# A GRU followed by conditioned attention on one core: q and k made inside the recurrence, x and residuals handled in pairs of steps, the last tile in halves, and the next scores issued first

**Trace summary.** How to read it: one execution, slowest core, us unless ns; L and a number is a source line. 1 busy time by engine, 2 the same in 40 slices (tenths; PEclk the granted TensorE clock), 3 DMA queues, 4 the chain that set the end, 5 groups by cost and what they waited for, 6 DMA issues and landing times.

```text
span 162.6 us, 9185 instructions
## 1 busy us (share of the span) xinstructions
PE 126.3 (78%) x3928; PEld 97.9 (60%) x3928; DVE 116.0 (71%) x448; ACT 72.0 (44%) x263; POOL 49.7 (31%) x85
## 2 busy tenths in 40 slices
PE   5987655588878768687787878779999768997862
PEld 2446544487757556576665767568888546765631
DVE  2154629757888888888888887847743819999971
ACT  0302312124334232333433333029999999789420
POOL 6600009971280741302213024400043222443111
PEclk9999999779999999999999999999999987999999
DMA  1998970001000011000110001270000000011111
GB/s 30 263 235 178 216 159 6 4 6 43 21 2 0 2 32 33 0 2 0 30 37 0 0 0 31 60 238 0 2 0 0 4 0 4 15 53 36 46 55 65
DMA packets 13260, 7.76 MB, mean 48 GB/s; under 512 B 9912, under 2 KB 12216, under 8 KB 13240
## 3 DMA queue, kind: packets, MB, share of 16 engines
q1 hardware_dynamic: 12824, 6.69, 16.9%
q10 hardware_dynamic: 416, 0.81, 1.9%
HBM read 5.39 MB, written 2.10 MB: 46 GB/s over the span
## 4 chain that ended last, share of the span: by engine, by line
DVE 48%; ACT 16%; issue 14%; PE 13%; DMA 4%; ACTq 2%; DVEq 1%
DVE u_sb L564 6%; ACT vblk L410 6%; DVE H L567 5%; DVE bank L559 4%; DMA Whh<-in_L_cond_W_hh_dram 4%; ACT n_sb L387 4%; DVE rh L557 4%; DVE X L501 4%; DVE y L515 3%; PE bank L686 3%; DVE y L512 3%; PE psS L686 3%; DVE sm L626 3%; DVE mx L622 2%; DVE xT L492 2%
## 5 line engine op out<-in xcount | busy, mean ns | idle before, releaser
L379 ACT ACTIVATE r_sb<-bank 128x64 f32<-128x64 f32 x32 | 7.1, 223 | 48.6 <-PE bank L686 48.6
L686 PE MATMUL bank<-Whh,hT 128*32 128x64 f32 x512 | 14.1, 227 | 16.2 <-DVE hT L570 14.6
L686 PE MATMUL psS<-Wih,xT 128*32 128x64 f32 x1024 | 21.2, 222 | 4.0 <-issue 4.0
L686 PEld LDWEIGHTS bank<-Whh,hT 128*32 128x32 f32 x512 | 9.0, 111 | 20.2 <-DVE hT L570 19.1
L686 PE MATMUL psS<-Whh,hT 128*32 128x64 f32 x1024 | 20.9, 223 | 0.0
L686 PEld LDWEIGHTS psS<-Wih,xT 128*32 128x32 f32 x1024 | 17.4, 112 | 4.4 <-issue 4.4
L324 POOL TENSOR_TENSOR rms<-ms,half 128x4 f32<-128x4 f32 x8 | 8.2, 1027 | 37.7 <-DVE ms L505 37.7
L686 PEld LDWEIGHTS psS<-Whh,hT 128*32 128x32 f32 x1024 | 17.4, 113 | 0.0
L333 POOL TENSOR_TENSOR qkn<-qk,qkr 128x512 f32<-128x512 f32 x8 | 8.4, 1058 | 25.9 <-ACT qkr L403 20.9
L686 PE MATMUL bank<-Wih,xT 128*32 128x64 f32 x512 | 14.2, 228 | 1.0 <-issue 0.9
L564 DVE SCALAR_TENSOR_TENSOR u_sb<-z_sb,n_sb 128x64 f32<-128x64 f32 x32 | 10.9, 342 | 4.8 <-ACT n_sb L387 4.3
(11 more groups left out here) (113 smaller groups left out, 288.6 us busy)
## 6 DMA issues: line engine op xcount, KB each, us to landing
x_scratch<-X SPq DMA_DIRECT2D x16, 64.0 KB, 1.8
x1tok<-x_scratch SPq DMA_DIRECT2D x1, 1024.0 KB, 5.3
out_dram<-fin SPq DMA_DIRECT2D x8, 128.0 KB, 1.7
Wih<-in_L_cond_W_ih_dram SPq DMA_DIRECT2D x4, 192.0 KB, 3.9
Whh<-in_L_cond_W_hh_dram ACTq DMA_DIRECT2D x4, 192.0 KB, 5.7
Wqkv<-in_L_cond_W_qkv_dram SPq DMA_DIRECT2D x4, 192.0 KB, 4.6
X<-in_x_dram SPq DMA_DIRECT2D x4, 176.0 KB, 4.6
Wemb<-in_L_cond_W_emb_dram SPq DMA_DIRECT2D x4, 128.0 KB
```

The source lines that it names most:

```text
L686: last = pe.matmul(ps[32 * j:32 * j + 32, :, :], stationary, moving[:, :, C * j:C * j + C], start=start, stop=stop, skip_group_check=True)
```

**Old kernel.**

| what | value |
|---|---|
| time, median of 3 (lowest to highest) | 165.32 us (164.39 to 166.14) |
| the profiled execution's own time | 164.44 us |
| its span | 162.6 us |
| TensorE matmul busy | 126.3 us (78%) |
| VectorE busy | 116.0 us (71%) |
| ScalarE busy | 72.0 us (44%) |
| GpSimd busy | 49.7 us (31%) |
| chain that ended last, by engine | DVE 48%, ACT 16%, issue 14%, PE 13% |

**Computes.**

```python
# x: [32, 32, 256]; cond: [32, 256]
def gru(h, inputs):                      # h = cond, one step per t
    gi = x_t @ W_ih + b_ih;  gh = h @ W_hh + b_hh
    r = sigmoid(i_r + h_r);  z = sigmoid(i_z + h_z)
    n = tanh(i_n + r * h_n)
    h = (1 - z) * n + z * h
x = x + gru(cond, x)                     # x1
scale, shift = split(cond @ W_emb + b_emb)
xn = rms_norm(x, g_norm) * (1 + scale) + shift
q, k, v = split(xn @ W_qkv)              # 16 heads of 16
q, k = rms_norm(q, g_q), rms_norm(k, g_k)
o = softmax(q @ k.T * 16 ** -0.5) @ v    # within each sequence
x = x + o + o @ W_out
```

**Change tried.** q and k are now made in tiles of four steps by all 32 sequences, inside the recurrence: x1 is kept transposed, multiplied by the gain, and projected in two halves of 256 columns by plain float32 matmuls; the token's rms is applied to the product instead of to the input, and the shift's share is added from one product made early. The head norms, the transposes and the two masked copies of k (four before) follow within the next steps. Matmuls for x and the biases of the next step write the same banks as this step's gates, each as soon as the gate has been read. x is transposed and the residual added for two steps at once. The tile of the last four steps is finished after the recurrence, in halves (k first). v is projected inside the attention, with the token's rms, brought through DRAM to the sequences' order, applied when the v operand is laid out. x1 is added by two more matmuls of each output projection, and the attention issues the scores of the next tile before this tile's product with v. The filler matmuls behind the recurrence and in the attention are gone.

```diff
+        psQK = banks[6]
+        psT = banks[7]
+        psTq, psQ_last = banks[6], banks[5]
+        psV = [banks[4], banks[5]]
+        psO, psY = banks[6], banks[7]
...
+            def rms_to_batches(q):
+                sp.wait_ge(g_rms, q + 1)
+                sp.dma_start(rms_by_tile[q], rms[:, q:q + 1]).then_inc(d_rms, 16)
+                sp.wait_ge(d_rms, 16 * (q + 1))
+                for b in range(BT):
+                    sp.dma_start(rms_b[32 * b + G * q:32 * b + G * q + G, :], rms_by_batch[q, b],
+                                 allow_slow_non_contiguous=True).then_inc(d_rmsb, 16)
+
...
+            def with_shift(q):
+                pool.wait_ge(v_x1, 2 * q + 2)
+                pool.wait_ge(v_qk, 1)
+                pool.tensor_tensor(tile_by_t(x1c, q), tile_of(x1T, q), cT[:, :, :].unsqueeze(2).broadcast_to([P, A, G, B]),
+                                   ALU.add).then_inc(g_x1c, 1)
...
+            for q in range(NQ - 1):
+                if q >= 1:
+                    head_rms(q - 1)
+                gained_by_batch(q)
+                token_rms(q)
+                if q >= 1:
+                    head_norm(q - 1)
+                with_shift(q)
...
+            def squares(q):
+                act.wait_ge(v_x1, 2 * q + 2)
+                if q >= 1:
+                    act.wait_ge(p_ss, q)
+                act.activation(xsq[:, :, :], tile_of(x1T, q).rearrange("p a t b -> p a (t b)"), ACT.Square).then_inc(a_xsq, 1)
...
+                if t % G == 0 and t >= G:
+                    squares(t // G - 1)
+                if t % G == 2 and t >= G:
+                    qk_squares(t // G - 1)
+                if t % G == 3 and t >= 2 * G:
+                    q_T(t // G - 2)
+                if t % G == 0 and t >= 3 * G:
+                    k_T(t // G - 3, 0)
+                if t % G == 1 and t >= 3 * G:
+                    k_T(t // G - 3, 1)
...
+            def x_pair(v, t):
+                dve.wait_ge(d_x[part_of(t)], 16 * (XCUT[1] if t < XCUT[1] else J))
+                dve.transpose(v[:, :, :, :].rearrange("p s a b -> p (s a b)"),
+                              X[:, t:t + 2, :].rearrange("p t c -> p (t c)")).then_inc(v_xT, 1)
...
+            def residual_pair(v, t):
+                dve.wait_ge(v_hT, t + 3)
+                dve.tensor_tensor(x1T[:, :, t:t + 2, :], v[:, :, :, :].rearrange("p s a b -> p a s b"),
+                                  hT[:, t % G:t % G + 2, :, :].rearrange("p s a b -> p a s b"), ALU.add).then_inc(v_x1, 1)
...
+            def scale_and_shift(q):
+                dve.wait_ge(p_qk, q + 1)
                 dve.wait_ge(g_rms, q + 1)
-                dve.wait_ge(v_x1, first + G)
-                dve.wait_ge(v_ms, 1)
-                dve.wait_ge(v_yT, first)
-                dve.tensor_tensor(y0[:, :, :], X1[:, s, :], rms[:, s].unsqueeze(2).broadcast_to(wide), ALU.mult).then_inc(v_y0, 1)
...
+                    dve.wait_ge(g_qkn, q + 1)
+                dve.scalar_tensor_tensor(out=qk[:, :], in0=psQK, scalar=rms[:, q:q + 1], in1=s_tok[:, :],
+                                         op0=ALU.mult, op1=ALU.add).then_inc(v_qk, 1)
...
+                q, m = t // G, t % G
+                if m == 0 and q >= 1:
+                    residual_pair(xB, t - 2)
+                    gained(q - 1)
+                if m == 1:
+                    x_pair(xB, t + 1)
+                    if q >= 1:
+                        mean_square(q - 1)
+                if m == 2:
+                    residual_pair(xA, t - 2)
+                    if q >= 1:
+                        scale_and_shift(q - 1)
+                if m == 3:
+                    if q + 1 < NQ:
+                        x_pair(xA, t + 1)
+                    if q >= 1:
+                        head_sums(q - 1)
...
+            residual_pair(xB, T - 2)
+            gained(NQ - 1)
+            head_inverses(NQ - 2)
+            mean_square(NQ - 1)
+            head_norm(NQ - 2)
+            last_scale_and_shift(1)
+            last_scale_and_shift(0)
+            last_head_sums(1)
+            last_head_sums(0)
+            dve.wait_ge(v_ss, NQ + 1)
+            dve.wait_ge(qk_r, NQ - 1)
+            dve.tensor_scalar(qkms[:, :], qkss[:, :], 1.0 / DH, EPS, ALU.mult, ALU.add).then_inc(v_ms2, 1)
+            head_inverses(NQ - 1)
+            last_head_norm(1)
+            last_head_norm(0)
+            last_q_T()
...
+                softmax_shift(n)
+                if n >= 1:
+                    o_norm(n - 1)
+                p_transpose(n)
+            o_norm(NT - 1)
...
+            def bias_start(ps, g0, g1):
+                for j in range(J):
+                    pe.matmul(ps[quarter(j)], to_jb[0:BIAS_ROWS, quarter(j)], bias[0:BIAS_ROWS, g0:g1, :], start=True, stop=False,
+                              skip_group_check=True)
+
+            def gate_part(ps, stationary, w, gate, stop):
+                for a in range(A):
+                    for j in range(J):
+                        last = pe.matmul(ps[quarter(j), :], stationary[:, a, :], w[:, a, gate, C * j:C * j + C],
+                                         start=False, stop=stop and a == A - 1, skip_group_check=True)
+                return last
...
+            def step(t, phase, more=True, fresh=None):
+
+                h = state(phase)
+                pe.wait_ge(v_hT, t + 1)
+                gate_part(psR, h, whh, 0, True).then_inc(p_r, 1)
+                gate_part(psN[:, 0, :], h, whh, 2, True).then_inc(p_hn, 1)
+                gate_part(psZ, h, whh, 1, True).then_inc(p_z, 1)
+                if more:
+                    if fresh is not None:
+                        pe.wait_ge(v_xT, fresh)
+                    pe.wait_ge(a_r, t + 1)
+                    x_part_r(phase + 1)
+                    pe.wait_ge(a_z, t + 1)
+                    x_part_z(phase + 1)
+                    pe.wait_ge(v_npre, t + 1)
+                    x_part_n(phase + 1)
+
...
+            def sum_squares():
+                for a in range(A):
+                    last = pe.matmul(psSS, xsq[:, a, :], ones_1[:, :], start=a == 0, stop=a == A - 1)
+                last.then_inc(p_ss, 1)
+
+            def project(part, ps=psQK):
+                cols = slice(D * part, D * part + D)
+                for a in range(A):
+                    last = pe.matmul(ps[:, cols], xg_t[:, a, :, :].rearrange("p t b -> p (t b)"), Wqkv[:, a, cols],
+                                     start=a == 0, stop=a == A - 1)
                 return last
...
+            step(2, 2)
+            pe.wait_ge(d_qkv, 16 * J)
+            pe.wait_ge(v_gs, 5)
+            for c in range(A):
+                for a in range(A):
+                    last = pe.matmul(psSV[:, c, :], Wqkv[:, a, 2 * D + P * c:2 * D + P * c + P], shiftT[:, a, :],
+                                     start=a == 0, stop=a == A - 1)
+            last.then_inc(p_sv, 1)
+            for a in range(A):
+                last = pe.matmul(psT, shift4[:, a, :, :].rearrange("p g b -> p (g b)"), Wqkv[:, a, 0:2 * D],
+                                 start=a == 0, stop=a == A - 1)
+            last.then_inc(p_stok, 1)
+            pe.wait_ge(v_sv, 1)
+            pe.wait_ge(c_wout, A)
+            for a in range(A):
+                for j in range(J):
+                    last = pe.matmul(psC[quarter(j), :], svT[:, a, :], Wout[:, a, C * j:C * j + C], start=a == 0, stop=a == A - 1,
+                                     skip_group_check=True)
+            last.then_inc(p_c, 1)
+
+            with pe.Fori(0, TURNS) as turn:
+                t = turn * G + FIRST
+                step(t, 3, fresh=turn * 2 + 3)
+
+                step(t + 1, 0)
+                pe.wait_ge(a_xsq, turn + 1)
+                sum_squares()
+                pe.wait_ge(v_xg, turn + 1)
+                pe.wait_ge(v_qk, turn + 1)
+                project(0)
+
+                step(t + 2, 1, fresh=turn * 2 + 4)
+                project(1).then_inc(p_qk, 1)
+
+                step(t + 3, 2)
+                pe.wait_ge(g_qkn, turn + 1)
+                pe.wait_ge(a_k, turn * 2 + 2)
+                qk_transposes()
+            step(T - 1, 3, more=False)
 
...
+            scores(0)
...
             for n in range(NT):
+                if n + 1 < NT:
+                    scores(n + 1)
+                if n + 2 < NT:
+                    project_v(n + 2)
                 if n >= 1:
+                    out_project(n - 1)
+                attend(n)
+            out_project(NT - 1)
```

More of the change, by code:

```diff
@@ L29 @@
 G = 4
+NQ = T // G
 HEADS, DH = 16, 16
@@ L33, with build @@
 HC = P // DH
[L34 to L39, removed]
 EPS = 1e-6
[L41 to L44, removed]
 BIAS_GROUPS = (0, 64, 96)
 BIAS_ROWS = 100
[L47 to L62, removed]
+TURNS = NQ - 1
+FIRST = 3
+VW = BT * DH + BT
+WARM = 7
+XCUT = [0, 2, 10, T]
+FIRST_B = 8
+def build(nc, x, cond, w_ih, w_hh, b_ih, b_hh, w_emb, b_emb, g_norm, w_qkv, g_q, g_k, w_out, out, scratch):
     with ExitStack() as ctx:
@@ L142, in build @@
```

(225 more changed lines are left out.)

592 lines of the change are left out of this document (255 added, 337 removed).

**Estimate beforehand.** The prediction took the serial recurrence, 2.445 us a step, as the bound there, and VectorE in the attention before; 162.6 + 12 - 21 + 3 = 156.6 us of span gave 158.4 us of time, range 149 to 167.

**Outcome.** New time over old: 1.179, so slower.

| kernel | time, us | ratio to before, 95% interval |
|---|---|---|
| before | 165.13 (164.39 to 166.14) | |
| after | 194.31 (193.46 to 195.58) | 1.179 (1.171 to 1.186) |

The change makes the kernel 29.2 us slower. The profiled execution of the kernel after took 194.07 us, with a span of 192.4 us.

What follows compares the result with a forecast made beforehand.

Steps and rivals of the forecast that it cites:

- 12 us more for the recurrence: Recurrence: added projections, transposes, wide VectorE passes and early shift products make the steps end 12 us later.
- 21 less for the stage behind it: Between last step and first scores: 32 us of norms, projection and transposes go, an 11 us chain remains, saving 21.
- The strongest way to end slower: Recurrence: projections and waits for ScalarE and GpSimd cost 1.1 us in most steps, 30 us, time 176; slower had 0.18.
- The side work adds 1.5 us to a turn, 10 us in all.: Four-step turn: first projection 0.9 us, second 0.3, transposes 0.1, wide VectorE passes 0.2; 10 us over seven turns.
- The early shift products cost 2 us.: Recurrence: shift products made early cost about 2 us, on top of the turns' 10.
- VectorE's norms shorten nothing by going.: Recurrence steps of 2.445 us: norms only fill VectorE's wait for matmuls, so removing them saves nothing by itself.
- The last tile's chain takes 11 us.: Behind the last step: some twenty short serial operations, a GpSimd power and two table loads take 11 us.
- The attention grows by 3 us.: Attention: TensorE's added work makes six tiles about 4.0 us each, against 3.06 apart; the stage grows about 3 us.

Runs made afterwards that it cites:

- the narrow products: Kernel after without the seven rms trips, q and k products inside the loop narrowed from 256 to 16 columns, one more warm-up matmul: 167.29 us, ratio 0.992.

**Why the prediction was wrong.**

The prediction was 158.4 us (149 to 167), with faster by over 1% at 0.76. Measured were 194.3 us. The sum was 12 us more for the recurrence, 21 less for the stage behind it, and 3 more for the attention.

**The main cause was not in the sum at all.** The prediction priced matmuls, VectorE passes and waits, and left out the trip of the token's rms through DRAM, though the diff shows it: for each tile a store of one float from each of 128 partitions, a wait for its landing, and four loads. Such a store takes about 7 us to land (6.89 us for the last one). In the kernel before, stores of 64 KB landed in 1.8 us:

```profile
x_scratch<-X SPq DMA_DIRECT2D x16, 64.0 KB, 1.8
```

While the store of single floats is in flight, TensorE stops in the middle of matmuls that wait for nothing, for 0.95 to 3.41 us, and goes on near its landing. ScalarE and VectorE hold too: in the last of these stops in the recurrence they sat idle for 4.24 and 3.85 us before operations whose inputs were ready by the times of the trace. TensorE's seven stops add up to 16.1 us. Four stretches at half the clock (1.2 instead of 2.4 GHz) fall in the loop, 17 us together, each beginning during such a stop or within 2 us of its end; what they add to the stops was not tried alone.

With the seven trips in the recurrence left out, the kernel took 174.98 us instead of 194.31; seven such trips added to the kernel before took it from 164.88 to 183.15 us. With the small stores kept and their loads left out it took 188.99 us, and with each of these stores replaced by one of 128 rows of 512 bytes 173.17 us (one execution each). So the form of the store matters, not its bytes; whether by the size of its packets or because the floats lie together in DRAM is open. The Trainium skill, "DMA: Bandwidth & Descriptors" (Specifications), gives 512 bytes as the least transfer for full rate and says that the DMA engine does a read-modify-write below that. The packets of 4 bytes are below it, but so are the packets of 256 bytes of the 64 KB stores that landed in 1.8 us, so being below 512 bytes is not enough for the slow landing, and no run here shows whether a read-modify-write causes it.

**The trips are not the whole miss.** Without the seven in the recurrence the kernel still took 174.98 us, outside the range. Its span of 173.7 us is 17.1 over the forecast one: the recurrence grew by 19.4 us instead of 12, and the stages behind it came out nearly 10 us longer than forecast.

**The strongest way to end slower named 30 us more in the recurrence and 176 us of time, for another reason:** it put the loss down to products and waits for ScalarE and GpSimd. The recurrence grew by 39.2 us, and by 19.4 without the trips.

**Point by point, on the kernel without the seven trips** (its span is 11.1 us over before's):

- *The side work adds 1.5 us to a turn, 10 us in all.* Measured: turns of 12.08 us against 10.23, and 12.7 us from the fifth step to the last. Mechanism mostly right. The first product in front of h's matmuls costs about 1 us, as said. The rest comes from elsewhere: the second product and the transposes are hidden, and VectorE is held up by GpSimd, which was not foreseen. The two engines in that kernel, in order of time (start us, us):

```profile
87.64 1.06 POOL L319 TENSOR_TENSOR qkn<-qk,qkr 128x512 f32<-128x512 f32 x1
87.78 1.00 DVE L604 SCALAR_TENSOR_TENSOR u_sb<-z_sb,n_sb 128x64 f32<-128x64 f32 x1 [0.17 <-ACT n_sb L383]
88.65 0.74 POOL L308 TENSOR_TENSOR x1c<-x1T,cT 128x256 f32<-128x256 f32 x1
88.88 0.58 DVE L608 TENSOR_TENSOR h_sb<-zh,u_sb 128x64 f32<-128x64 f32 x1
```

  Two VectorE operations that take 0.23 us elsewhere end at 88.78 and 89.46, each less than 0.1 us behind the end of the GpSimd operation beside it: together 1.1 us more in a turn. The Trainium skill, "GPSIMD Engine Reference" (Specifications), has GpSimd's SBUF interface shared with VectorE, in contention where a VectorE operation has two SBUF inputs; by that rule the trace agrees, since both stretched operations have two.

- *The early shift products cost 2 us.* Mis-sized. The fifth step ends 6.7 us later than in the kernel before; in the kernel after it was 4.8, and in the other variants 3.0 to 6.5. In the kernel after, the four matmuls of 512 columns of the shift took 3.17 us in the chain, in a half-clock stretch. The loads of W_qkv and idle TensorE time around them lie in the same stretch.
- *VectorE's norms shorten nothing by going.* Right: steps without side work took 2.49 to 2.50 us, and 2.42 before. The prediction's 2.445 us a step was misread, though: from 34.70 to 98.27 us are 25 steps and not 26, so a step took 2.54 us on average.
- *The last tile's chain takes 11 us.* Nearly right: from the last transposed h to the first scores it is 11.9 us in the kernel after and 13.1 here, and 11.4 without the last trip too.
- *The attention grows by 3 us.* Wrong: from the first scores to the end are 41.3 us (41.4 in the kernel after), and 30.9 before. The steady period was fairly well forecast (3.77 us a tile in the kernel after, 4.0 said), but six tiles of 4.0 us instead of 3.06 make 5.6 us, not 3. What was left out is the fill: the first v operand waits for the last trip of the rms (in the kernel after 6.89 us to land, then four issues of 0.63 us and 1.85 us to landing), and ScalarE lays out v before each exponential, with TensorE at half clock. Without that last trip too, the kernel took 170.59 us instead of 174.98.

What the trips cost (19.3 us), the last one (4.4) and the narrow products (a turn 1.1 us shorter) are shown by runs. GpSimd's part and the price of the early products are read from traces, not tried alone. With the products narrowed, GpSimd's operations fell beside others and the two stretched ones took 0.23 us each, which fits.

Left open is how a small store stops the engines. A hint: in the kernel after, two packets of instructions took 3.05 and 2.82 us while such a store was in flight, and in the kernel before with trips added three took 2.42, 2.84 and 2.74 us, where the others of the kernel after took 0.3 to 1.8 us. But in its later stops no packet of instructions is on record. Nor is such a store the only thing that can stop TensorE: the kernel before has two stops of this kind, of 2.55 and 1.48 us, which end at 22.33 and 26.14 us, in the stage of the loads and before any store.

**What to carry to other kernels.**

Price every DMA in a diff, by its packet size as well as its bytes, also where nothing seems to wait for it: a store of single floats can stop other engines. To change the layout of a few floats, one would try wide packets, or turn them on an engine that has time; neither was tried here for the rms itself. Look in the trace for idle stretches of "issue" that end near a landing. When side work moves to GpSimd, look at which VectorE operations of the serial chain it will run beside.

**What the runs showed of the hardware.**

- A store of 128 packets of 4 bytes to DRAM landed in 7.3 us and one of 128 packets of 512 bytes in 1.5 us, in the same kernel.
- TensorE stopped for up to 3.54 us, between matmuls that had no wait, while such a store was in flight, and in one of these stops ScalarE and VectorE sat idle for 4.24 and 3.85 us with their inputs ready. Seven trips (the store and four loads of single floats) cost 18.3 us in one kernel and 19.3 us in another.
- Stores of 64 KB in packets of 256 bytes landed in 1.8 us in the kernel before.
- Two VectorE operations of 128 x 64 with two SBUF inputs, 0.23 us elsewhere, took 1.00 and 0.58 us beside GpSimd operations of 1.06 and 0.74 us.
- GpSimd's power of a 128 x 32 tile took 5.45 us each time, five times the 1.01 us of 128 x 4 columns in the kernel before; no other engine waited for it.
